# Sums of squares read by ScalarE's logarithm, and a new order of work on all engines

## The chip, the cores and the metric

One Trainium2 chip, with the same program on all 8 cores, each on its own slice of the 256 frequencies. The metric is the device time of the slowest core in microseconds.

## The reference

The input is `x` of shape (B=4, C=128, T=32, F=256). It goes through a norm over the channels, attention of the channels over the heads with a gate, a residual, a norm over time, and a mixture of 8 experts with a residual. In short:

```python
x = x + _L0_conv_ref(_ln_c(x), ...)          # norm over C, attention of C x C per head, gate
t = _to_tokens(x)
t = t + _L0_ffn_ref(_ln_t(t), ...)           # norm, three layers in 8 experts, routed sum
x = _from_tokens(t, x)

def _ln_c(v, eps=1e-06):
    m = jnp.mean(v, axis=1, keepdims=True)
    s = jnp.var(v, axis=1, keepdims=True)
    return (v - m) / jnp.sqrt(s + eps)

# experts (the BatchNorm has fixed mean and variance)
    h = jnp.einsum('bfd,edh->bfeh', x, W1) + b1
    h = jax.nn.relu(_bn(h, g1, be1, m1, v1))
    h = jnp.einsum('bfeh,ehk->bfek', h, W2) + b2
    h = jax.nn.relu(_bn(h, g2, be2, m2, v2))
    y = jnp.einsum('bfeh,ehd->bfed', h, Wo) + bo
    return jnp.einsum('bfed,fe->bfd', y, w)
```

## The kernel before

Each core reads all of `x` in 16 chunks through a ring of four, computes the first norm's statistics of each chunk (`stats`, `var`, `root`, `newton` or `pick`), and sums the normed input over time on TensorE (`sum`); from this come the attention and its values for the core's own 32 frequencies. The second norm follows (`x1`, `root_t`, `norm_t`), then 64 units (batch, expert, half of 512 columns) pass layer 1, layer 2 and layer 3, each as three fp32r matmuls of high and low parts. The route is a mean over the batches, so layer 3 starts only when the last batch's attention and logits are done; until then 36 units are stored after layer 2. Each engine runs its own steps in a fixed order, the places in `PLAN`, and waits on semaphores for the others. The steps `busy` are matmuls of 128x128 zeros that nothing reads.

Of the kernel before, what the change touches and what calls it, by code (L numbers as in the profile page):

```python
# [13 lines left out]
P = 128  # L14
# [33 lines left out]
STATS_PARTS = 4  # L48

# [31 lines left out]
    "busy": (0, 1, 2, 3, 4, 5, 6, 7, 8, 9, 10, 11, 12, 13, 14, 15, 16, 17, 18, 19, 20, 21, 22, 23, 24, 26, 27, 28, 29,  # L81
        30, 31, 32, 33, 34, 36, 37, 38, 39, 41, 42, 43, 44, 45, 46, 47, 48, 49, 52, 54, 55, 56, 57, 61, 64, 65, 66,
        67, 68, 69, 71, 72, 76, 78, 79, 80, 81, 82, 83, 85, 86, 89, 90, 91, 92, 94, 95, 96, 97, 99, 100, 101, 102,
        103, 106, 107, 108, 109, 110),
    "sum": (25, 35, 50, 51, 53, 73, 98, 117, 124, 132, 136, 139, 154, 162, 174, 179, 182),
    "wr_mean": (40,),
    "proj": (58, 127, 160, 198),
    "key_rows": (59, 135, 177, 211),
    "weights_T": (60, 63, 70, 74),
    "scores": (62, 130, 175, 201),  # L90
    "se1": (75, 140, 183, 216),
    "se2": (77, 142, 185, 217),
    "attn_T": (84, 146, 188, 221),
    "values": (87, 88, 150, 151, 190, 191, 223, 224),
    "x1_T": (93, 104, 153, 158, 193, 196, 226, 229),
    "xn_T": (105, 118, 163, 164, 202, 203, 236, 237),
# [3 lines left out]
    "logits": (113, 168, 206, 232),  # L100
# [3 lines left out]
    "logits_T": (120, 173, 209, 234),  # L104
    "route_T": (239,),
    "route_parts": (240, 241),
    "spread": (244, 245, 247, 248),
    "layer3_stored": (252, 254, 255, 260, 261, 265, 268, 270, 274, 275, 282, 283, 289, 290, 296, 298, 303, 307, 321,
        322, 324, 325, 327, 334, 341, 342, 343, 345, 346, 349, 350, 354, 357, 358, 360, 361),
    "layer3": (None,) * 36 + (256, 259, 262, 263, 269, 277, 279, 284, 294, 295, 299, 302, 304, 308, 311, 314, 317,  # L110
        320, 323, 331, 337, 347, 348, 352, 355, 362, 363, 364),
    "stats": (0, 1, 2, 3, 5, 6, 7, 8, None, 10, 11, 12, None, 13, 15, 16, 24, 25, 26, 28, 38, 39, 41, 42, 45, 47, 48,
        52, 56, 58, 59, 60, 61, 64, 65, 67, 68, 70, 74, 75, 76, 79, 81, 82, 83, 87, 88, 90, 96, 97, 100, 101, 102,
        104, 105, 110, 114, 116, 117, 118, 122, 124, 125, 126),
    "var": (4, 9, 14, 19, 20, 29, 44, 54, 62, 69, 78, 84, 93, 103, 113, 121, 128),
    "wr_centre": (17,),
    "prm_var": (18,),
    "newton": (21, 22),
    "centre": (23, 72, 109, 137),
    "k_copy": (27, 77, 115, 144),  # L120
    "top": (30, 31, 85, 86, 130, 131, 145, 146),
    "low_weights": (32, 34, 43, 51),
    "gate_sum": (33, 35, 89, 91, 132, 133, 151, 153),
    "se_in": (36, 92, 134, 154),
    "se_relu": (37, 95, 136, 155),
    "gate": (40, 98, 138, 157),
    "x1": (46, 50, 106, 108, 140, 141, 159, 160),
    "norm_t": (49, 55, 111, 143, 162),
    "xn_low": (53, 66, 119, 120, 147, 148, 167, 168),
# [4 lines left out]
    "logits_add": (73, 129, 150, 164),  # L134
    "low_bo": (161,),
    "route_shift": (165,),
    "route_share": (166,),
    "route_low": (170, 171),
    "stored_low_odd": (174, 180, 186, 189, 192, 199, 207, 213, 219, 225, 242, 245, 247, 262, 263, 266, 270, 275),
    "weigh": (None,) * 36 + (176, 177, 181, 182, 188, 193, 195, 200, 202, 209, 214, 215, 220, 224, 227, 230, 233, 236,  # L140
        239, 246, 250, 252, 256, 259, 265, 271, 274, 277),
    "low2": (None,) * 36 + (178, 179, 183, 184, 190, 196, 198, 203, 206, 212, 217, 218, 222, 226, 229, 232, 235, 238,
        241, 248, 253, 255, 258, 261, 267, 273, 276, 279),
    "add_experts": (205, 208, 243, 244, 268, 269, 278, 280),
    "column": (0,),
    "root": (1, 2, 6, 9, 10, 16, 24, 31, 38, 44, 50, 53, 60, 68, 83, 90, 94),
    "scalar_stats": (3, 4, 5, 7),
    "prm_root": (8,),
    "w1_sum": (11,),
    "scale_weights": (12, 14),  # L150
    "q_copy": (13, 47, 91, 114),
    "high_weights": (15, 17, 20, 21),
    "exp": (18, 19, 54, 56, 96, 98, 122, 126),
    "se_exp": (22, 61, 101, 131),
    "attn_T_copy": (23, 66, 104, 134),
    "x1_copy": (25, 28, 72, 76, 108, 111, 141, 142),
    "root_t": (26, 30, 75, 112, 143),
    "xn_rest": (27, 37, 79, 115, 147),
    "xn_copy": (29, 39, 81, 82, 117, 118, 151, 152),
# [3 lines left out]
    "logits_copy": (34, 87, 121, 146),  # L163
    "relu2": (35, 40, 43, 45, 49, 51, 55, 57, 62, 64, 67, 70, 73, 77, 80, 84, 88, 92, 95, 97, 102, 105, 107, 110, 116,
        123, 124, 128, 130, 136, 137, 140, 145, 154, 158, 164),
    "high_wo": (132,),
    "high_bo": (138,),
    "route_exp": (149,),
    "route_copy": (153,),
    "route_high": (155, 156),  # L170
    "spread_copy": (159, 160, 162, 163),
    "stored_high": (165, 166, 168, 171, 172, 177, 178, 179, 182, 183, 188, 189, 190, 195, 196, 200, 201, 205, 206,
        210, 213, 223, 224, 225, 226, 227, 234, 239, 240, 241, 243, 244, 246, 247, 250, 251),
    "high2": (None,) * 36 + (169, 170, 175, 176, 180, 185, 187, 192, 194, 199, 203, 204, 208, 211, 214, 216, 218, 220,
        222, 228, 231, 233, 236, 238, 245, 249, 252, 253),
    "pick": (0, 1, 2, None, None, 7, 8, 10, 13, 15, 17, 19, 21, 23, 27, 29, 31),
# [3 lines left out]
    "xn_first": (9, 11, 25, 34, 41),  # L180
    "low1_pool": (12, 14, 16, 18, 20, 22, 24, 26, 28, 30, 32, 33, 35, 36, 37, 39, 40, 42),
    "low_wo": (38,),
    "weigh_stored": (43, 44, 45, 48, 49, 50, 52, 53, 55, 56, 58, 59, 60, 63, 64, 65, 67, 68, 70, 71, 72, 74, 75, 76,
        77, 79, 80, 81, 82, 83, 84, 85, 87, 88, 90, 91),
    "stored_low_even": (46, 47, 51, 54, 57, 61, 62, 66, 69, 73, 78, 86, 89, 92, 93, 94, 95, 96),
}

VECTOR_STEPS = ("prm_var", "stats", "var", "newton", "centre", "k_copy", "top", "gate_sum", "se_in", "se_relu", "gate", "x1",
                "norm_t", "xn_low", "logits_add", "wr_centre", "low_weights", "low1", "weigh", "low2", "stored_low_odd", "route_shift",
                "route_share", "low_bo", "route_low", "add_experts")  # L190
POOL_STEPS = ("params", "params_w1", "scale_second", "pick", "xn_first", "low_wo", "low1_pool", "weigh_stored", "stored_low_even")
# [11 lines left out]
def build_program(bacc):  # L203
# [17 lines left out]
    with ctx:  # L221
# [54 lines left out]
        attn = sb("attn", [P, C])  # L276
        attn_T = sb("attn_T", [P, C])
        bn6_t = sb("bn6_t", [P, TQ // 2, 6])
        var_t = sb("var_t", [P, TQ])
        guess_t = sb("guess_t", [P, TQ])  # L280
        newton_t = sb("newton_t", [P, TQ])
        rstd_t = sb("rstd_t", [P, TQ])
# [1112 lines left out]
```

## Time and profile before

| | before |
|---|---|
| time, median of 2 (us) | 244.01 (243.91 to 244.12) |
| profiled execution, its own time (us) | 244.37 |
| its span, first to last instruction, slowest core (us) | 242.6 |
| PE / DVE / ACT / POOL busy (us) | 227.8 / 194.3 / 168.0 / 142.1 |
| chain of waits: PE / DVE / ACT / issue / DMA | 66% / 17% / 6% / 5% / 5% |
| matmuls on zeros (L954), busy on PE (us) | 26.8 |

The 40 slices of the span (6.07 us each), a digit being the tenths of a slice in which the engine was busy, and for PEclk the granted TensorE clock in tenths of full speed:

```profile
PE   8479999999999999999999998899999999999994
DVE  0484789999998999666656578499899899999983
ACT  2138884378688689996999899865575565667640
POOL 4144630437565736643432542999999999994520
PEclk9959999999999999999999999999999999999999
```

### The profile page before, as it was taken

The page shows a single profiled execution, that of the slowest core. Times are in us where ns is not written, and L with a number is a line of the kernel's source. Part 1 is how long each engine was busy: PE and PEld are TensorE (multiplying, and loading weights), DVE is VectorE, ACT ScalarE, POOL GpSimd, SP SyncE. Part 2 cuts the span into 40 slices and gives each one's busy share as a digit, 9 for nine tenths or more (in the row PEclk, how much of TensorE's full clock was granted, in tenths as well). Part 3 has the DMA queues.
Part 4 walks back from the last instruction along what each step waited for, and adds up shares of the span by engine and source line. Part 5 has one row for each costly group of instructions (what it writes and reads, how often), then busy time and mean ns, then how long its engine had stood idle before and what let it go on. Part 6 is the DMA issues. An engine that isn't in the chain of part 4 may idle for free.

```text
span 242.6 us, 5049 instructions; the slowest of 8 cores (240.0 to 242.6 us)
## 1 busy us (share of the span) xinstructions
PE 227.8 (94%) x1651; PEld 178.5 (74%) x1651; DVE 194.3 (80%) x508; ACT 168.0 (69%) x423; POOL 142.1 (59%) x190
## 2 busy tenths in 40 slices
PE   8479999999999999999999998899999999999994
PEld 8478788877677886778866874477687777788883
DVE  0484789999998999666656578499899899999983
ACT  2138884378688689996999899865575565667640
POOL 4144630437565736643432542999999999994520
PEclk9959999999999999999999999999999999999999
DMA  6999999544567455000110000885002000100022
GB/s 174 261 313 324 280 389 331 165 159 163 194 244 281 163 164 186 3 0 3 27 63 0 4 0 5 177 183 163 1 0 89 0 0 0 69 22 0 9 78 86
DMA packets 7489, 28.95 MB, mean 119 GB/s; under 512 B 976, under 2 KB 1064, under 8 KB 5544
## 3 DMA queue, kind: packets, MB, share of 16 engines
q1 hardware_dynamic: 7464, 28.64, 37.2%
q8 instruction: 13, 0.21, 0.4%
q14 instruction: 12, 0.10, 0.1%
HBM read 26.51 MB, written 2.13 MB: 118 GB/s over the span
## 4 chain that ended last, share of the span: by engine, by line
PE 66%; DVE 17%; ACT 6%; issue 5%; DMA 5%; SPq 0%; ACTq 0%; DVEq 0%
PE ps L746 6%; DVE bn L1159 6%; PE ps L725 6%; PE ps L749 5%; PE ps L747 5%; PE ps L728 5%; PE ps L726 5%; DMA ring<-x_pos 5%; PE ps L841 4%; PE ps L854 3%; PE ps L785 3%; PE ps L780 3%; PE ps L779 3%; PE ps L806 3%; PE ps L803 2%
## 5 line engine op out<-in xcount | busy, mean ns | idle before, releaser
L699 POOL TENSOR_TENSOR h<-h,w_buf 128x512 f32<-128x512 f32 x36 | 49.2, 1393 | 4.5 <-ACT w_buf L1120 4.5
L1159 DVE BATCH_NORM_STATS2 bn<-ring 128x6 f32<-128x256 f32 x124 | 43.1, 411 | 10.1 <-DMA ring<-x_pos 10.0
L692 POOL TENSOR_TENSOR h_lo<-h_raw,h_hi 128x512 fp32r<-128x512 f32 x18 | 23.1, 1283 | 26.8 <-ACT h_hi L1077 26.8
L1079 ACT ACTIVATE h_hi<-ps 128x512 fp32r<-128x512 f32 x46 | 27.5, 597 | 12.5 <-PE ps L749 10.3
L1319 DVE SCALAR_TENSOR_TENSOR h_lo<-ps,h_hi 128x512 fp32r<-128x512 f32 x46 | 31.2, 680 | 5.4 <-ACT h_hi L1079 5.3
L703 POOL TENSOR_TENSOR stored_lo<-h,stored_hi 128x512 fp32r<-128x512 f32 x18 | 25.3, 1408 | 8.9 <-ACT stored_hi L1096 8.7
L1089 ACT ACTIVATE h<-ps,prm 128x512 f32<-128x512 f32 x36 | 24.4, 686 | 6.3 <-PE ps L749 5.8
L1096 ACT ACTIVATE stored_hi<-h 128x512 fp32r<-128x512 f32 x36 | 22.4, 632 | 8.9 <-POOL h L699 4.7
L725 PE MATMUL ps<-xn_hi,w_hi 128*128 128x512 f32 x64 | 27.4, 429 | 0.9 <-DVE h_lo L1319 0.9
L746 PE MATMUL ps<-h_hi,w_hi 128*128 128x512 f32 x64 | 27.9, 436 | 0.1
L954 PE MATMUL ps<-zeros 128*128 128x128 f32 x176 | 26.8, 309 | 1.0 <-POOL zeros L644 1.0
L954 PEld LDWEIGHTS ps<-zeros 128*128 128x128 f32 x176 | 24.6, 220 | 2.2 <-issue 1.2
L749 PE MATMUL ps<-h_lo,w_hi 128*128 128x512 f32 x64 | 25.4, 397 | 0.3 <-DVE h_lo L1319 0.3
L728 PE MATMUL ps<-xn_lo,w_hi 128*128 128x512 f32 x64 | 25.4, 398 | 0.2 <-DVE xn_lo L1274 0.2
L726 PE MATMUL ps<-xn_hi,w_lo 128*128 128x512 f32 x64 | 25.2, 394 | 0.0
L747 PE MATMUL ps<-h_hi,w_lo 128*128 128x512 f32 x64 | 25.1, 392 | 0.0
L1324 DVE TENSOR_TENSOR stored_lo<-h,stored_hi 128x512 fp32r<-128x512 f32 x18 | 21.2, 1179 | 4.2 <-ACT stored_hi L1096 4.1
L841 PE MATMUL ps<-ring,pick 128*32 128x128 f32 x512 | 19.0, 288 | 5.5 <-POOL pick L674 5.1
L1101 ACT ACTIVATE h_hi<-ps 128x512 fp32r<-128x512 f32 x28 | 16.6, 598 | 9.7 <-DVE ps L1331 9.6
L549 POOL TENSOR_TENSOR newton<-var,guess 128x16 f32<-128x16 f32 x15 | 3.3, 221 | 33.6 <-ACT guess L969 33.6
L1331 DVE SCALAR_TENSOR_TENSOR ps<-ps,prm,w_buf 128x512 f32<-128x512 f32 x28 | 20.8, 750 | 2.0 <-PE ps L749 1.9
L841 PEld LDWEIGHTS ps<-ring,pick 128*32 128x32 f32 x512 | 14.0, 111 | 9.8 <-POOL pick L674 5.5
(159 smaller groups left out, 509.3 us busy)
## 6 DMA issues: line engine op xcount, KB each, us to landing
ring<-x_pos SPq DMA_DIRECT2D x15, 1024.0 KB, 6.7
w_buf<-route_rows SPq DMA_DIRECT2D x12, 256.0 KB, 9.5
x<-x_chan SPq DMA_DIRECT2D x4, 512.0 KB, 11.4
x_own<-x_own_in SPq DMA_DIRECT2D x4, 512.0 KB, 12.2
out<-x SPq DMA_DIRECT2D x8, 256.0 KB, 2.1
ring<-x_pos SPq DMA_DIRECT2D x2, 512.0 KB, 14.9
w_T_sb<-w_T SPq DMA_DIRECT2D x2, 512.0 KB, 15.6
wqk_sb<-wqk_T SPq DMA_DIRECT2D x1, 512.0 KB, 17.4
```

The costliest lines, as they stand in the source:

```text
L699: pool.tensor_tensor(h2[a][:], h2[a][:], w_buf[:, e, columns(j)], ALU.mult).then_inc(stored_weighed, 1)
L725: pe.matmul(z, w_hi[W1][:, e], xn_hi[b][:, columns(j)], start=True, stop=False)
L726: pe.matmul(z, w_lo[W1][:, e], xn_hi[b][:, columns(j)], start=False, stop=False)
L728: pe.matmul(z, w_hi[W1][:, e], xn_lo[b][:, columns(j)], start=False, stop=True).then_inc(z1_full, 1)
L746: pe.matmul(z, w_hi[W2][:, e], h1_hi[:, u % 2], start=True, stop=False)
L747: pe.matmul(z, w_lo[W2][:, e], h1_hi[:, u % 2], start=False, stop=False)
L749: pe.matmul(z, w_hi[W2][:, e], h1_lo[:, u % 2], start=False, stop=True).then_inc(z2_full, 1)
L841: mm = pe.matmul(ws_ps[quad:quad + HD, h // 4], pick[:, b % 2, h, j], chunk_view(k)[:, h, :, j], start=(q == 0 and j == 0 and h < 4), stop ...
L954: pe.matmul(ps[:, 2, 0:P], zeros[:], zeros[:], start=True, stop=True)
L1079: act.activation(h1_hi[:, b % 2], z, ACT.Relu).then_inc(h1_hi_ready, 1)
L1159: op = dve.bn_stats(bn6[:, n % 2, h], chunk_view(k)[:, h].rearrange("p c j -> p (c j)"))
L1319: dve.scalar_tensor_tensor(h1_lo[:, b % 2], ps[:, bank1(b)], 0.0, h1_hi[:, b % 2].bitcast(F32), ALU.max, ALU.subtract).then_inc(h1_lo_read ...
```

## The change

- The steps `var` (17, of the first norm), the same step inside `x1` (5, of the second norm) and `prm_var` leave VectorE. ScalarE's `Ln` reads the sums of squares that the statistics leave, with scale 1/C and the epsilon as a bias from a small table.
- The variance that the Newton step needs is made by GpSimd just before its steps (15 of 17 pieces), or folded into the three operations of the short form on VectorE.
- The buffer of the statistics has 3 slots instead of 2, and is free again when the Newton step is done, not when the variance is.
- All places in `PLAN` are new. Matmuls on zeros: 80 instead of 88; 39 instead of 25 stand before the first `sum`.

```diff
 PLAN = {
-    "busy": (0, 1, 2, ..., 23, 24, 26, ..., 108, 109, 110),
-    "sum": (25, 35, 50, 51, 53, 73, 98, 117, 124, 132, 136, 139, 154, 162, 174, 179, 182),
+    "busy": (0, 1, 2, ..., 37, 38, 40, ..., 97, 100, 102),
+    "sum": (39, 49, 62, 68, 69, 90, 99, 111, 115, 125, 130, 132, 147, 166, 167, 171, 172),
...
-    "layer1": (111, 112, 115, 116, ...
+    "layer1": (103, 104, 107, 109, ...
...
-        bn6 = sb("bn6", [P, 2, HEADS, 6])
+        bn6 = sb("bn6", [P, BN_SLOTS, HEADS, 6])
+        eps = sb("eps", [P, 3])
...
+        def squares(n, heads):
+            return bn6[:, n % BN_SLOTS, slice(*heads), 2:6:3]
+        def squares_t(tiles):
+            return bn6_t[:, tiles[0] // 2:tiles[1] // 2, 2:6:3]
+        def wait_stats(eng, n):
+            eng.wait_ge(bn_done, n + 1)
+            wait(eng, scalar_bn_done, sum(1 for k, h in SCALAR_STATS if piece_of(k, h) <= n))
...
-        def newton_short(eng, link, v, y, t, out_, signal):
-            link(eng.tensor_tensor(t, y, y, ALU.mult))
-            link(eng.scalar_tensor_tensor(t, v, -0.5, t, ALU.mult, ALU.mult))
+        def newton_short(eng, link, m2, small, y, t, out_, signal):
+            link(eng.scalar_tensor_tensor(t, y, -0.5 / C, y, ALU.mult, ALU.mult))
+            link(eng.scalar_tensor_tensor(t, m2, C * small, t, ALU.add, ALU.mult))
             eng.scalar_tensor_tensor(out_, t, 1.5, y, ALU.add, ALU.mult).then_inc(signal, 1)
...
                     if s == "pick":
...
+                        wait_stats(pool, b)
+                        link(pool.tensor_scalar(var[:, b % 2, heads], squares(b, PIECES[b][1]), 1.0 / C, LN_C_EPS,
+                                                ALU.mult, ALU.add))
                         pool.wait_ge(guess_ready, b + 1)
                         newton_step(pool, link, var[:, b % 2, heads], guess[:, b % 2, heads], newton[:, heads], own, rstd_ready)
...
-                def root(v, out_, signal):
+                def root(v, scale, small, out_, signal):
                     chained[0] += 1
-                    act.activation(out_, v, ACT.Ln).then_inc(act_chain, 1)
+                    act.activation(out_, v, ACT.Ln, scale=scale, bias=small).then_inc(act_chain, 1)
...
                     if s == "root":
-                        act.wait_ge(var_ready, b + 1)
+                        wait_stats(act, b)
                         wait_newton(act, b - 2)
                         heads = slice(*PIECES[b][1])
-                        root(var[:, b % 2, heads], guess[:, b % 2, heads], guess_ready)
+                        root(squares(b, PIECES[b][1]), 1.0 / C, eps_c, guess[:, b % 2, heads], guess_ready)
...
                     if s == "stats":
...
-                            wait(dve, var_ready, n - 1)
+                            wait_newton(dve, n - BN_SLOTS)
...
-                    if s == "var":
-                        dve.wait_ge(bn_done, b + 1)
-                        wait(dve, scalar_bn_done, sum(1 for k, h in SCALAR_STATS if piece_of(k, h) <= b))
-                        wait_newton(dve, b - 2)
-                        heads = slice(*PIECES[b][1])
-                        dve.tensor_scalar(var[:, b % 2, heads], bn6[:, b % 2, heads, 2:6:3],
-                                          1.0 / C, LN_C_EPS, ALU.mult, ALU.add).then_inc(var_ready, 1)
...
                     if s == "x1":
...
-                                dve.tensor_scalar(var_t[:, slice(*tiles)].rearrange(pair, j=2),
-                                                  bn6_t[:, tiles[0] // 2:tiles[1] // 2, 2:6:3], 1.0 / C, LN_T_EPS,
-                                                  ALU.mult, ALU.add).then_inc(var_t_ready, 1)
```

## Rows read from the trace of the kernel before

**Rows 1.** The chain that ended last: start us, us, what (L1167, L1255: variance)

```profile
21.79 1.53 issue
23.32 0.73 DVE var L1167
...
45.08 0.42 DVE var_t L1255
...
55.97 0.46 DVE var L1167
```

**Rows 2.** Groups between 30 and 62 us: count | busy us, mean ns | idle before

```profile
L1167 DVE TENSOR_SCALAR var<-bn 128x16 f32<-128x16 f32 x5 | 2.0, 394 | 0.0
```

**Rows 3.** Windows: length, busy us (instructions) of each engine, clock, DMA share, GB/s

```profile
130.00:150.00 20.00, 18.18 (x104) 13.57 (x104) 14.19 (x53) 18.35 (x43) 9.20 (x9) 1.00 0.01 3
150.00:170.00 20.00, 18.58 (x73) 12.79 (x72) 15.88 (x20) 14.20 (x26) 17.89 (x14) 1.00 0.69 159
...
190.00:210.00 20.00, 20.00 (x87) 15.75 (x86) 18.54 (x28) 12.32 (x21) 20.00 (x16) 1.00 0.00 0
```

More of the change, by code:

```diff
@@ L48 @@
 STATS_PARTS = 4
+BN_SLOTS = 3
 SCALAR_STATS = ((2, 0), (2, 1), (3, 0), (3, 1))
@@ L80 @@
 PLAN = {
[L81 to L84, printed above, removed]
-    "sum": (25, 35, 50, 51, 53, 73, 98, 117, 124, 132, 136, 139, 154, 162, 174, 179, 182),
-    "wr_mean": (40,),
@@ L87 @@
[L87 to L96, printed above, removed]
[3 rows of a table removed]
-    "logits": (113, 168, 206, 232),
[3 rows of a table removed]
-    "logits_T": (120, 173, 209, 234),
-    "route_T": (239,),
@@ L106 @@
[L106 to L114, printed above, removed]
@@ L115 @@
-    "var": (4, 9, 14, 19, 20, 29, 44, 54, 62, 69, 78, 84, 93, 103, 113, 121, 128),
-    "wr_centre": (17,),
[L117 to L127, printed above, removed]
@@ L128 @@
-    "norm_t": (49, 55, 111, 143, 162),
-    "xn_low": (53, 66, 119, 120, 147, 148, 167, 168),
[4 rows of a table removed]
[L134 to L147, printed above, removed]
+    "busy": (0, 1, 2, 3, 4, 5, 6, 7, 8, 9, 10, 11, 12, 13, 14, 15, 16, 17, 18, 19, 20, 21, 22, 23, 24, 25, 26, 27,
+        28, 29, 30, 31, 32, 33, 34, 35, 36, 37, 38, 40, 41, 42, 43, 44, 45, 46, 47, 48, 50, 51, 52, 53, 54, 55, 56,
+        57, 58, 59, 60, 61, 63, 64, 65, 66, 67, 71, 72, 73, 81, 82, 83, 84, 85, 86, 88, 95, 96, 97, 100, 102),
@@ new lines @@
+    "sum": (39, 49, 62, 68, 69, 90, 99, 111, 115, 125, 130, 132, 147, 166, 167, 171, 172),
+    "wr_mean": (70,),
+    "proj": (74, 120, 152, 184),
+    "key_rows": (78, 126, 168, 204),
+    "weights_T": (75, 76, 79, 80),
+    "scores": (77, 123, 165, 191),
+    "se1": (87, 131, 173, 208),
+    "se2": (89, 133, 175, 209),
+    "attn_T": (91, 136, 178, 212),
+    "values": (92, 93, 141, 142, 181, 183, 215, 217),
+    "x1_T": (94, 98, 144, 149, 186, 187, 220, 221),
+    "xn_T": (101, 117, 154, 155, 193, 195, 227, 228),
[3 rows of a table added]
@@ new lines @@
+    "logits": (105, 159, 200, 223),
[3 rows of a table added]
+    "logits_T": (108, 163, 202, 224),
+    "route_T": (230,),
+    "route_parts": (231, 232),
+    "spread": (235, 236, 239, 240),
+    "layer3_stored": (244, 245, 251, 252, 258, 259, 260, 268, 274, 275, 276, 281, 283, 284, 288, 289, 290, 300, 301,
+        312, 313, 326, 327, 331, 332, 333, 338, 339, 340, 341, 344, 345, 346, 352, 353, 354),
+    "layer3": (None,) * 36 + (246, 250, 256, 265, 266, 267, 273, 280, 285, 286, 287, 295, 296, 307, 308, 309, 314,
+        319, 320, 321, 325, 342, 343, 349, 350, 351, 355, 356),
@@ new lines @@
+    "stats": (0, 1, 2, 3, 4, 5, 6, 7, None, 8, 9, 10, None, 11, 12, 13, 18, 19, 20, 22, 30, 35, 36, 37, 41, 42, 43,
+        44, 47, 49, 50, 51, 53, 54, 55, 56, 57, 58, 59, 62, 63, 64, 68, 69, 72, 74, 75, 81, 82, 85, 86, 87, 88, 94,
+        95, 97, 98, 99, 100, 105, 106, 107, 108, 109),
+    "wr_centre": (17,),
+    "newton": (14, 15),
+    "centre": (16, 61, 92, 119),
+    "k_copy": (21, 67, 104, 125),
+    "top": (24, 25, 70, 73, 111, 113, 128, 129),
+    "low_weights": (23, 26, 32, 33),
+    "gate_sum": (27, 28, 76, 77, 114, 115, 134, 135),
@@ new lines @@
+    "se_in": (29, 78, 116, 136),
+    "se_relu": (31, 79, 118, 137),
+    "gate": (34, 83, 120, 139),
+    "x1": (38, 39, 89, 91, 122, 123, 141, 142),
+    "norm_t": (40, 46, 93, 124, 143),
+    "xn_low": (45, 71, 101, 102, 130, 131, 153, 154),
[4 rows of a table added]
+    "logits_add": (66, 110, 132, 145),
+    "low_bo": (159,),
+    "route_shift": (146,),
+    "route_share": (147,),
+    "route_low": (149, 150),
+    "stored_low_odd": (156, 163, 169, 176, 183, 190, 191, 195, 207, 218, 231, 235, 237, 244, 247, 250, 256, 257),
@@ new lines @@
+    "weigh": (None,) * 36 + (155, 157, 162, 164, 170, 171, 178, 179, 184, 186, 192, 193, 200, 201, 208, 210, 215,
+        216, 220, 226, 227, 233, 238, 239, 245, 246, 254, 255),
+    "low2": (None,) * 36 + (158, 160, 167, 168, 173, 174, 181, 182, 185, 187, 194, 196, 203, 205, 211, 212, 217, 222,
+        223, 228, 232, 236, 242, 243, 251, 252, 258, 259),
+    "add_experts": (197, 202, 224, 225, 253, 260, 261, 262),
+    "column": (1,),
+    "root": (0, 2, 5, 9, 10, 17, 24, 30, 37, 41, 48, 53, 61, 69, 83, 92, 93),
@@ L148 @@
+    "scalar_stats": (3, 4, 6, 7),
     "prm_root": (8,),
     "w1_sum": (11,),
[L150 to L159, printed above, removed]
[3 rows of a table removed]
-    "logits_copy": (34, 87, 121, 146),
@@ L164 @@
[L164 to L173, printed above, removed]
@@ L174 @@
-    "high2": (None,) * 36 + (169, 170, 175, 176, 180, 185, 187, 192, 194, 199, 203, 204, 208, 211, 214, 216, 218, 220,
-        222, 228, 231, 233, 236, 238, 245, 249, 252, 253),
-    "pick": (0, 1, 2, None, None, 7, 8, 10, 13, 15, 17, 19, 21, 23, 27, 29, 31),
+    "scale_weights": (12, 13),
+    "q_copy": (14, 49, 89, 107),
+    "high_weights": (15, 16, 20, 21),
+    "exp": (18, 19, 55, 56, 94, 95, 125, 126),
+    "se_exp": (22, 60, 100, 131),
+    "attn_T_copy": (23, 64, 102, 133),
+    "x1_copy": (25, 31, 72, 76, 109, 110, 141, 142),
@@ new lines @@
+    "root_t": (26, 27, 74, 108, 143),
+    "xn_rest": (28, 38, 79, 113, 146),
+    "xn_copy": (29, 50, 81, 82, 117, 118, 155, 159),
[3 rows of a table added]
+    "logits_copy": (34, 87, 123, 145),
+    "relu2": (35, 39, 43, 44, 46, 51, 54, 59, 62, 65, 68, 70, 73, 77, 80, 84, 88, 90, 98, 99, 103, 106, 112, 115,
+        119, 120, 122, 128, 130, 134, 137, 139, 144, 147, 156, 163),
+    "high_wo": (136,),
+    "high_bo": (150,),
+    "route_exp": (148,),
+    "route_copy": (151,),
+    "route_high": (153, 154),
+    "spread_copy": (157, 158, 162, 167),
@@ L177 @@
+    "stored_high": (164, 165, 166, 171, 176, 177, 178, 182, 184, 189, 190, 195, 196, 197, 198, 200, 203, 205, 206,
+        213, 214, 218, 227, 231, 232, 233, 237, 239, 240, 243, 244, 245, 246, 249, 250, 251),
+    "high2": (None,) * 36 + (169, 170, 174, 175, 181, 183, 187, 188, 191, 192, 201, 202, 207, 210, 212, 215, 219,
+        220, 223, 224, 228, 230, 236, 238, 247, 248, 252, 253),
+    "pick": (0, 1, 2, None, None, 7, 8, 10, 13, 15, 17, 19, 21, 26, 27, 29, 30),
     "params": (3,),
@@ L179 @@
     "scale_second": (5, 6),
[L180 to L185, printed above, removed]
+    "xn_first": (9, 11, 24, 34, 41),
+    "low1_pool": (12, 14, 16, 18, 20, 22, 23, 25, 28, 31, 32, 33, 35, 36, 37, 38, 40, 42),
+    "low_wo": (39,),
+    "weigh_stored": (43, 44, 45, 48, 49, 50, 51, 52, 55, 56, 57, 58, 61, 62, 63, 64, 66, 67, 70, 71, 72, 75, 76, 77,
+        78, 79, 80, 81, 82, 83, 84, 86, 88, 89, 90, 95),
+    "stored_low_even": (46, 47, 53, 54, 59, 60, 65, 68, 69, 73, 74, 85, 87, 91, 92, 93, 94, 96),
 }
-VECTOR_STEPS = ("prm_var", "stats", "var", "newton", "centre", "k_copy", "top", "gate_sum", "se_in", "se_relu", "gate", "x1",
+VECTOR_STEPS = ("stats", "newton", "centre", "k_copy", "top", "gate_sum", "se_in", "se_relu", "gate", "x1",
                 "norm_t", "xn_low", "logits_add", "wr_centre", "low_weights", "low1", "weigh", "low2", "stored_low_odd", "route_shift",
@@ L278, in build_program @@
         bn6_t = sb("bn6_t", [P, TQ // 2, 6])
-        var_t = sb("var_t", [P, TQ])
         guess_t = sb("guess_t", [P, TQ])
@@ L419, in build_program @@
         zeroed = sem("zeroed")
-        var_ready = sem("var_ready")
+        eps_ready = sem("eps_ready")
         guess_ready = sem("guess_ready")
         act_chain = sem("act_chain")
-        var_t_ready = sem("var_t_ready")
         guess_t_ready = sem("guess_t_ready")
-        prm_var_ready = sem("prm_var_ready")
         prm_guess_ready = sem("prm_guess_ready")
@@ L629, in fold_params @@
                     pool.wait_ge(table_loaded, 16)
+                    link(pool.tensor_scalar(prm_var_sb[:], prm_in[:, 3], BN_EPS, None, ALU.add))
                     pool.wait_ge(prm_guess_ready, 1)
@@ L642, in fold_w1_mean @@
                     pool.tensor_scalar(tmp_all[:, NORM1], tmp_all[:, NORM1], 1.0 / C, None, ALU.mult).then_inc(prm_ready, 1)
+                for i, small in enumerate((LN_C_EPS, LN_T_EPS, BN_EPS)):
+                    op = pool.memset(eps[:, i:i + 1], small)
+                op.then_inc(eps_ready, 1)
                 pool.memset(zeros[:], 0.0).then_inc(zeroed, 1)
@@ L962, in _ @@
                 chained = [0]
-                def root(v, out_, signal):
+                def root(v, scale, small, out_, signal):
                     chained[0] += 1
-                    act.activation(out_, v, ACT.Ln).then_inc(act_chain, 1)
+                    act.activation(out_, v, ACT.Ln, scale=scale, bias=small).then_inc(act_chain, 1)
                     act.wait_ge(act_chain, chained[0])
                     act.activation(out_, out_, ACT.Exp, scale=-0.5).then_inc(signal, 1)
+                eps_c, eps_t, eps_bn = (eps[:, i:i + 1] for i in range(3))
                 act.preload_act_table_set(LN_EXP_TABLES)
+                act.wait_ge(eps_ready, 1)
                 for s, b in in_order(SCALAR_STEPS):
@@ L977, in _ @@
                         act.wait_ge(x_signal(k, PIECES[n][1]), 16 if PIECES[n][1][0] else 16 * (k // RING + 1))
-                        wait(act, var_ready, n - 1)
+                        wait_newton(act, n - BN_SLOTS)
                         wait(act, scalar_bn_done, b)
@@ L987, in _ @@
                                                 bias=minus_mean[:, b, j:j + 1],
-                                                accum_out=bn6[:, n % 2, h, 2 + 3 * j:3 + 3 * j])
+                                                accum_out=bn6[:, n % BN_SLOTS, h, 2 + 3 * j:3 + 3 * j])
                         op.then_inc(scalar_bn_done, 1)
                     if s == "prm_root":
-                        act.wait_ge(prm_var_ready, 1)
-                        root(prm_var_sb[:], prm_guess_sb[:], prm_guess_ready)
+                        act.wait_ge(table_loaded, 16)
+                        root(prm_in[:, 3], 1.0, eps_bn, prm_guess_sb[:], prm_guess_ready)
                     if s == "w1_sum":
@@ L1049, in _ @@
                     if s == "root_t":
-                        act.wait_ge(var_t_ready, b + 1)
-                        part = slice(*NORMS[b][1])
-                        root(var_t[:, part], guess_t[:, part], guess_t_ready)
+                        at, tiles = NORMS[b]
+                        act.wait_ge(bn_t_done, HALVES * at + tiles[1] // (TQ // 2))
+                        if at:
+                            act.wait_ge(rstd_t_ready, b)
+                        root(squares_t(tiles), 1.0 / C, eps_t, guess_t[:, slice(*tiles)].rearrange("p (i j) -> p i j", j=2),
+                             guess_t_ready)
                     if s == "xn_rest":
@@ L1133, in _ @@
                     b, half = divmod(b, HALVES) if s in ("top", "gate_sum", "x1", "xn_low", "low_weights") else (b, None)
-                    if s == "prm_var":
-                        dve.wait_ge(table_loaded, 16)
-                        dve.tensor_scalar(prm_var_sb[:], prm_in[:, 3], BN_EPS, None, ALU.add).then_inc(prm_var_ready, 1)
                     if s == "low_weights":
@@ L1155, in _ @@
                             dve.wait_ge(x_signal(k, heads), 16 if heads[0] else 16 * (k // RING + 1))
-                            wait(dve, var_ready, n - 1)
+                            wait_newton(dve, n - BN_SLOTS)
                         for h in range(first, last):
                             if h in own:
-                                op = dve.bn_stats(bn6[:, n % 2, h], chunk_view(k)[:, h].rearrange("p c j -> p (c j)"))
+                                op = dve.bn_stats(bn6[:, n % BN_SLOTS, h], chunk_view(k)[:, h].rearrange("p c j -> p (c j)"))
                         if last == heads[1]:
                             op.then_inc(bn_done, 1)
-                    if s == "var":
-                        dve.wait_ge(bn_done, b + 1)
-                        wait(dve, scalar_bn_done, sum(1 for k, h in SCALAR_STATS if piece_of(k, h) <= b))
-                        wait_newton(dve, b - 2)
-                        heads = slice(*PIECES[b][1])
-                        dve.tensor_scalar(var[:, b % 2, heads], bn6[:, b % 2, heads, 2:6:3],
-                                          1.0 / C, LN_C_EPS, ALU.mult, ALU.add).then_inc(var_ready, 1)
                     if s == "newton":
@@ L1175, in _ @@
                         dve.wait_ge(guess_ready, at + 1)
-                        newton_short(dve, link, var[:, at % 2, heads], guess[:, at % 2, heads],
+                        newton_short(dve, link, squares(at, PIECES[at][1]), LN_C_EPS, guess[:, at % 2, heads],
                                      newton_vector[:, heads], own, rstd_vector_ready)
@@ L1250, in _ @@
                         op.then_inc(bn_t_done, 1)
-                        for n, (at, tiles) in enumerate(NORMS):
-                            if at == b and tiles[1] == (half + 1) * TQ // 2:
-                                dve.wait_ge(bn_t_done, HALVES * b + half + 1)
-                                wait(dve, rstd_t_ready, n)
-                                dve.tensor_scalar(var_t[:, slice(*tiles)].rearrange(pair, j=2),
-                                                  bn6_t[:, tiles[0] // 2:tiles[1] // 2, 2:6:3], 1.0 / C, LN_T_EPS,
-                                                  ALU.mult, ALU.add).then_inc(var_t_ready, 1)
                     if s == "norm_t":
@@ L1266, in _ @@
                             dve.wait_ge(logits_added, at)
-                        newton_short(dve, link, var_t[:, part], guess_t[:, part], newton_t[:, part], rstd_t[:, part], rstd_t_ready)
+                        newton_short(dve, link, squares_t(tiles), LN_T_EPS, guess_t[:, part].rearrange(pair, j=2),
+                                     newton_t[:, part].rearrange(pair, j=2), rstd_t[:, part].rearrange(pair, j=2), rstd_t_ready)
                         dve.wait_ge(rstd_t_ready, b + 1)
```

26 rows, old and new, of the table PLAN are left out of this document.

## The prediction

> Two limits act in turn. Up to about 60 us the chain of waits runs through statistics and other small steps on VectorE and ScalarE, while TensorE is kept busy largely by matmuls on zeros. From there on TensorE is full of real work: 20.00 us busy of 20.00 between 190 and 210 us, and only 18.18 and 18.58 of 20 between 130 and 170 us [rows 3].
>
> The change takes the variance steps off VectorE: 17 for the first norm and five for the second. Those on the path set when real TensorE work can start. Near 22 us the chain holds 1.53 us of issue time and then 0.73 us of variance work [rows 1]; ScalarE has just finished its own sums of squares, so its logarithm can now follow at once. I count 1.5 us of those 2.3, since other loads still arrive in these microseconds. From 30 to 62 us VectorE does five variance steps in 2.0 us [rows 2], two of which show up in the chain at 0.46 and, for the second norm, 0.42 us [rows 1]. VectorE has hardly a gap there, so I count another 2.0 us, less half for attention steps that wait on TensorE anyway: 1.0 us. The steps after 62 us save VectorE time that TensorE hides. The eight fillers fewer also lie ahead of layer 1 and free nothing later. The new places may close part of the 3.2 us of gaps between 130 and 170 us [rows 3]; I count 0.5 us. GpSimd's extra step before each Newton step runs beside ScalarE's logarithm and costs nothing. The sum is 3.0 us: 244.0 less 3.0 gives 241.0 us.
>
> The strongest way to the other side: every queue is ordered anew, and if two or three fixed places in the last batch's attention and routing come too early, the gaps between 130 and 170 us double, which eats the 2.5 us won earlier and more and gives 245 us.
>
> I expect 241.0 us, between 237.5 and 244.6 us. Faster by over 2% (below 239.1 us) 0.22, within 2% 0.72, slower by over 2% 0.06.

## The result and the profile after

| | before | after |
|---|---|---|
| time, median (us) | 244.14 | 242.82 |
| ratio to before | | 0.9934 (0.9912 to 0.9957) |
| profiled execution, its own time (us) | 244.37 | 241.40 |
| its span, slowest core (us) | 242.6 | 239.6 |
| PE / DVE / ACT / POOL busy (us) | 227.8 / 194.3 / 168.0 / 142.1 | 225.3 / 188.2 / 167.4 / 145.0 |
| matmuls on zeros, busy on PE (us) | 26.8 | 22.6 |

The time fell by 0.66%, about 1.6 us of 244.0. (The medians are those of all runs; the ratio and everything by core below leave out runs in which a die or a core was disturbed.) The profiled execution is one of the better ones and shows 3.0 us less. Its 40 slices, each 5.99 us, to be held against those of before:

```profile
PE   8969877989999999999999989989999999999994
DVE  0483789899897998886457664999977998999883
ACT  2159893478898799967999999866565655356850
POOL 4155540458665268544242644999799939969840
PEclk9999998899999999999999999999999999999998
```

TensorE is still nearly full from the tenth slice on. Of the variance steps [rows 1, 2] VectorE has none left, so no row of after answers to them; where the one at 23.32 us stood there is now ScalarE's logarithm. First ScalarE, then VectorE, in the timeline of after (start us, us, engine, line, operation, out<-in, and in brackets the idle time before and what ended it):

```profile
22.05 0.39 ACT L1004 ACTIVATE same<-ring,minus_mean 128x128 f32<-128x128 f32 x1
22.35 0.19 ACT L1004 ACTIVATION_READ_ACCUMULATOR same<-ring,minus_mean 128x1 f32 x1
22.44 0.29 ACT L983 ACTIVATE prm_guess_sb<-table_sb,eps 128x16 f32<-128x16 f32 x1
...
22.89 0.29 ACT L983 ACTIVATE guess<-bn,eps 128x8 f32<-128x8 f32 x1
...
23.45 0.22 DVE L565 SCALAR_TENSOR_TENSOR newton_vector<-guess 128x8 f32<-128x8 f32 x1 [3.06 <-ACT guess L985]
```

The sums of squares end at 22.54 us and the logarithm of the piece starts at 22.89, with only the logarithm and exponential of the BatchNorm's variances between. VectorE had nothing to do in this stretch but wait for ScalarE, 3.06 us. The windows that answer to [rows 3] (length, busy us and instructions of PE, PEld, DVE, ACT and POOL, granted clock, DMA share, GB/s), from after:

```profile
130.00:150.00 20.00, 19.01 (x106) 13.65 (x105) 11.68 (x38) 18.91 (x41) 10.86 (x11) 1.00 0.06 10
150.00:170.00 20.00, 18.73 (x77) 13.93 (x77) 19.36 (x28) 13.56 (x26) 19.90 (x15) 1.00 0.55 151
...
190.00:210.00 20.00, 20.00 (x87) 15.73 (x85) 18.86 (x30) 10.91 (x21) 15.84 (x13) 1.00 0.10 39
```

TensorE's gaps between 130 and 170 us went from 3.2 to 2.3 us in these two cores, the slowest of each execution. The most telling view is the plainest one, the spans by core. Before, the eight lay between 240.0 and 242.6 us in the profiled execution, at clocks of 0.985 to 0.993. After (span and mean granted clock of each core):

```profile
core 0: 237.1 us, clock 0.998
core 1: 239.6 us, clock 0.990
core 2: 236.7 us, clock 1.000
core 3: 239.3 us, clock 0.993
core 4: 239.4 us, clock 1.000
core 5: 236.6 us, clock 1.000
core 6: 239.5 us, clock 1.000
core 7: 237.3 us, clock 1.000
```

After, the cores stand in two groups, four near 237 and four near 239.5 us, and the clock does not tell them apart: cores 2, 4, 5 and 6 all had 1.000. Before, they stood in two groups as well, four near 240.3 and four near 242.0 us. In both kernels each group holds one core of every neighbouring pair (0 and 1, 2 and 3, and so on), so the change did not make the two groups; it widened their distance from 1.7 to 2.5 us. Over 18 runs the mean of the eight spans is 238.4 us, the fastest core 236.6 and the slowest 240.6. In nine such runs of before, on the chip of the first experiments, the three are 241.4, 240.4 and 242.9. So the mean core won 3.0 us and the fastest 3.8, but the slowest, which is the metric, only 2.3. Where both kernels were measured side by side, in the second measurement below, the three are 2.5, 3.3 and 1.9 us.

### The profile page after: what moved, and what is told of

The parts are those of the page before. It is cut to its first block, busy times and chain, and to the rows that moved or that the text cites. A ratio compares the mean times of both kernels' runs of the same rounds, so it can differ in the third digit from the quotient of the medians.

```text
span 239.6 us, 5024 instructions; the slowest of 8 cores (236.6 to 239.6 us)
## 1 busy us (share of the span) xinstructions
PE 225.3 (94%) x1635; PEld 176.6 (74%) x1635; DVE 188.2 (79%) x485; ACT 167.4 (70%) x423; POOL 145.0 (61%) x209
## 4 chain that ended last, share of the span: by engine, by line
PE 46%; POOL 23%; issue 8%; DMA 8%; ACT 6%; DVE 5%; SPq 2%; POOLq 0%; ACTq 0%; DVEq 0%
POOL h L715 18%; DMA w_T_sb<-w_T 8%; POOL stored_lo L719 5%; PE ps L762 5%; PE ps L857 4%; PE ps L741 4%; PE ps L744 4%; PE ps L765 4%; PE ps L742 4%; PE ps L763 4%; PE ps L912 3%; PE ps L870 2%; DVE bn L1177 1%; PE ps L924 1%; SPq L578 1%
## 5 line engine op out<-in xcount | busy, mean ns | idle before, releaser
L1177 DVE BATCH_NORM_STATS2 bn<-ring 128x6 f32<-128x256 f32 x124 | 42.4, 411 | 10.9 <-DMA ring<-x_pos 10.8
L715 POOL TENSOR_TENSOR h<-h,w_buf 128x512 f32<-128x512 f32 x36 | 48.4, 1373 | 2.7 <-ACT w_buf L1141 2.6
L1324 DVE SCALAR_TENSOR_TENSOR h_lo<-ps,h_hi 128x512 fp32r<-128x512 f32 x46 | 30.8, 682 | 15.2 <-ACT h_hi L1100 15.2
L708 POOL TENSOR_TENSOR h_lo<-h_raw,h_hi 128x512 fp32r<-128x512 f32 x18 | 23.1, 1282 | 29.3 <-ACT h_hi L1098 29.3
L1117 ACT ACTIVATE stored_hi<-h 128x512 fp32r<-128x512 f32 x36 | 21.6, 632 | 7.4 <-PE ps L801 4.2
L970 PE MATMUL ps<-zeros 128*128 128x128 f32 x160 | 22.6, 300 | 1.1 <-POOL zeros L657 1.1
L970 PEld LDWEIGHTS ps<-zeros 128*128 128x128 f32 x160 | 21.0, 212 | 1.9 <-POOL zeros L657 1.1
L1343 DVE SCALAR_TENSOR_TENSOR h_lo<-ps,h_hi 128x512 fp32r<-128x512 f32 x28 | 18.7, 683 | 3.4 <-ACT h_hi L1122 3.1
L1329 DVE TENSOR_TENSOR stored_lo<-h,stored_hi 128x512 fp32r<-128x512 f32 x18 | 19.3, 1081 | 1.5 <-ACT stored_hi L1117 1.5
L857 PE MATMUL ps<-ring,pick 128*32 128x128 f32 x512 | 17.7, 278 | 2.7 <-POOL pick L690 1.9
L857 PEld LDWEIGHTS ps<-ring,pick 128*32 128x32 f32 x512 | 13.5, 108 | 6.6 <-POOL pick L690 3.1
## 6 DMA issues: line engine op xcount, KB each, us to landing
x_own<-x_own_in SPq DMA_DIRECT2D x4, 512.0 KB, 11.3
```

The lines of the kernel that those rows point to most:

```text
L715: pool.tensor_tensor(h2[a][:], h2[a][:], w_buf[:, e, columns(j)], ALU.mult).then_inc(stored_weighed, 1)
L857: mm = pe.matmul(ws_ps[quad:quad + HD, h // 4], pick[:, b % 2, h, j], chunk_view(k)[:, h, :, j], start=(q == 0 and j == 0 and h < 4), stop ...
L970: pe.matmul(ps[:, 2, 0:P], zeros[:], zeros[:], start=True, stop=True)
L1177: op = dve.bn_stats(bn6[:, n % BN_SLOTS, h], chunk_view(k)[:, h].rearrange("p c j -> p (c j)"))
L1324: dve.scalar_tensor_tensor(h1_lo[:, b % 2], ps[:, bank1(b)], 0.0, h1_hi[:, b % 2].bitcast(F32), ALU.max, ALU.subtract).then_inc(h1_lo_read ...
```

## Why a variance step was dear

The typical variance step takes VectorE 174 ns, but the ones in the chain took 0.42 to 0.73 us there. The timeline of before shows why: each ended with an instruction of GpSimd that ran beside it.

```profile
22.97 1.05 POOL L674 TENSOR_TENSOR pick<-rstd,table_sb 128x512 f32<-128x512 f32 x1
23.04 0.19 ACT L986 ACTIVATION_READ_ACCUMULATOR same<-ring,minus_mean 128x1 f32 x1
23.14 0.20 ACT L967 ACTIVATE prm_guess_sb<-prm_var_sb 128x16 f32<-128x16 f32 x1
23.32 0.79 DVE L1167 TENSOR_SCALAR var<-bn 128x8 f32<-128x8 f32 x2 [1.53 <-issue]
...
44.43 1.04 POOL L674 TENSOR_TENSOR pick<-rstd,table_sb 128x512 f32<-128x512 f32 x1 [0.18 <-POOL rstd L552]
45.08 0.42 DVE L1255 TENSOR_SCALAR var_t<-bn_t 128x4 f32<-128x4 f32 x1
...
55.09 1.31 POOL L692 TENSOR_TENSOR h_lo<-h_raw,h_hi 128x512 fp32r<-128x512 f32 x1
55.88 0.55 DVE L1167 TENSOR_SCALAR var<-bn 128x16 f32<-128x16 f32 x1
...
59.75 1.29 POOL L692 TENSOR_TENSOR h_lo<-h_raw,h_hi 128x512 fp32r<-128x512 f32 x1 [0.50 <-ACT h_hi L1077]
60.16 0.93 DVE L1167 TENSOR_SCALAR var<-bn 128x16 f32<-128x16 f32 x1
```

22.97 + 1.05 = 24.02 and the two variance steps are through at 24.11; 44.43 + 1.04 = 45.47 against 45.50; 55.09 + 1.31 = 56.40 against 56.43; 59.75 + 1.29 = 61.04 against 61.09. The statistics beside them (BATCH_NORM_STATS2) keep their 0.40 to 0.43 us whatever GpSimd does. The Trainium skill, page "SBUF — State Buffer", section "Who interferes with whom", states that a `tensor_scalar` of VectorE can, in a mode that uses both of its ports, take the port pair it shares with GpSimd, and that whoever issues first keeps it for the whole instruction while the other is blocked. The trace agrees, in the four places above. In this core 7 of the 22 variance steps of the two norms are held in this way, for 2.5 us together beyond the usual 174 ns each. The change moved 15 of the steps to GpSimd itself, where they took 209 to 213 ns.

Where no long instruction of GpSimd runs beside them, the steps cost little. The kernel with the new places and the steps kept (below) shows that: there GpSimd's `pick` is over before the same two steps start, and they take 0.31 us together instead of 0.79 (core 5):

```profile
21.45 0.31 DVE L1167 TENSOR_SCALAR var<-bn 128x8 f32<-128x8 f32 x2 [2.29 <-issue]
```

From the end of ScalarE's last sum of squares to VectorE's first step on the sums (`mean_f`) it takes 3.55 to 3.57 us in that kernel, 4.15 to 4.18 in seven of the eight cores before, and 3.74 to 3.75 in all eight after. So what the change removes in this stretch is the time held up by GpSimd; the steps themselves were cheaper than what replaced them.

## The experiments

Mean, fastest and slowest core below are averages over as many runs as given, each run giving the mean, the least and the greatest of its eight spans.

| kernel | ratio to before (95%) | runs | mean core | fastest | slowest |
|---|---|---|---|---|---|
| before, beside "steps out, old order" | | 9 | 241.4 | 240.4 | 242.9 |
| before, beside "measured again" | | 11 | 241.4 | 240.4 | 243.1 |
| after | 0.9934 (0.9912 to 0.9957) | 18 | 238.4 | 236.6 | 240.6 |
| after, measured again | 0.9915 (0.9866 to 0.9965) | 6 | 238.9 | 237.0 | 241.2 |
| steps out, old order | 0.9919 (0.9897 to 0.9940) | 5 | 239.6 | 238.7 | 240.6 |
| steps kept, new order | 1.0130 (1.0097 to 1.0164) | 4 | 243.1 | 241.4 | 246.1 |
| after with 25 fillers ahead | 0.9943 (0.9904 to 0.9982) | 7 | 239.2 | 237.1 | 241.5 |
| steps out, old order, 39 fillers ahead | 0.9922 (0.9873 to 0.9971) | 4 | 239.9 | 238.6 | 241.4 |
| steps out, old order, 8 late fillers out | 0.9837 (0.9704 to 0.9971) | 2 | 239.5 | 238.7 | 240.7 |

The first chip gives three rows that were measured beside each other (before, steps out, after with 25 fillers), a second one gives before, after measured again, steps kept and 39 fillers ahead.

### Steps out, old order

```diff
 # the code of the kernel after, with its third slot of statistics
-PLAN = {...}   # the new places
+PLAN = {...}   # the places of the kernel before, without var and prm_var
```

> The variance steps are out as in the change, but every place is the old one (88 matmuls on zeros, 25 ahead of the first sum). Theory A (the new order gives most, by smaller TensorE gaps after the first layer-1 matmul; the steps give only an earlier start): layer 1 starts about 1 us earlier than in the kernel before, the stretch from there to the end stays at 192 us, and the ratio to before is 0.996 (0.994 to 0.998). Theory B (the freed VectorE time gives most, and the order little): the ratio is that of the whole change, 0.993 or below. Theory C (the old order can't use the freed time): 0.999 to 1.001.

The ratio was 0.9919, the whole gain of the change, which is what theory B forecast; theory A had put it at 0.996. The spans of the profiled execution, all within 1.8 us of each other:

```profile
core 0: 240.3 us, clock 0.993
core 1: 238.6 us, clock 0.986
core 2: 239.4 us, clock 0.990
core 3: 240.4 us, clock 0.986
core 4: 238.9 us, clock 1.000
core 5: 240.0 us, clock 0.992
core 6: 239.9 us, clock 0.986
core 7: 238.8 us, clock 0.986
```

VectorE's part of the chain of waits fell from between 37 and 40 us to between 15 and 18 us in every core. The first layer-1 matmul starts at 48.5 us in the mean of the cores (before 49.1), and from there to the end it takes 191.0 to 191.2 us in every core (before 191.8 to 192.9). In core 0 that second part is won by 66 us: the same layer-2 matmul comes 17.24 us after the first layer-1 matmul before, and 16.36 us after it now; 0.6 us of it are left at the end, and 0.8 to 1.9 us in the other cores. The longest of the variance steps (58.24 to 59.16 us in this core, 0.92 us) lies in this stretch, ahead of VectorE's `h_lo`; the starts of the two layer-2 units behind it, 3.93 us apart before, are 3.20 us apart now. Before, TensorE waited 0.3, 0.2 and 0.2 us for VectorE's x1, h1 and xn between 44 and 66 us of core 0; now its list of waits is empty between 44 and 112 us.

The third slot of the statistics is part of this kernel and was not run by itself. Ahead of the first sums it brought nothing that can be seen: ScalarE's last sum of squares ends at 21.8 us in the mean of the cores before and at 21.9 us here.

### Steps kept, new order

```diff
 # the code of the kernel before
-PLAN = {...}
+PLAN = {...}   # the new places
+PLAN["prm_var"] = (13.5,)
+PLAN["var"] = (3.5, 7.5, 11.5, 13.6, 13.7, 22.5, 37.5, ...)   # behind the last stats of each piece
-                                wait(dve, rstd_t_ready, n)
+                                wait(dve, rstd_t_ready, n if at else 0)
```

The last line loosens a wait in the second norm's first batch: with the wait as it was, the engines would wait for each other without end in the new places. The statistics have two slots as before.

> The kernel before with the new places alone: the variance steps stay on VectorE, each right behind the last statistics of its piece, two buffers of statistics as before, and one wait inside the second norm's step loosened for the new order. Theory E: the mean core is 1 to 1.5 us better than before (240.2 us) but the cores lie 4 us apart, so the slowest is at 242.2 to 242.9 and the ratio is 0.997 to 1.002. Rival F (the places and the freed steps need each other: each step put back in a filled order delays it): the mean core is no better than before, 241.4 or above, and the ratio 1.002 or more.

The mean core got worse, not better, so rival F holds: without the freed steps the new order costs 1.3%. The variance steps of the first norm took up to 1294 ns there, 348 to 371 ns in the mean of the 15 large ones, against 256 to 264 ns before. In core 5, one of the fastest, these are the three largest of TensorE's waits between 44 and 150 us (line, releaser, total us, times, longest); all eight add up to 6.3 us, against 2.2 us in the same core and stretch before:

```profile
PE ps L901 <- DVE x_pos L1244: 2.1, 2, 1.6
PE ps L746 <- ACT h L1089: 1.3, 2, 1.0
PE ps L728 <- DVE xn_lo L1274: 0.9, 2, 0.6
```

I put the steps in by rule, at the next free place. A plan laid out with them in mind may do better; that was not tried.

### The kernel after, measured again

Unchanged, beside the kernel with the steps kept.

> The kernel after, unchanged, as the yardstick of the two kernels beside it. Theory E (the new order makes the mean core faster but spreads the cores, so that the slowest, which is the metric, gains little): mean of the eight spans 238.4 us, slowest less fastest core 4.0 us, against 241.4 and 2.5 in the kernel before; ratio 0.993.

The spread came back: 4.1 us between the fastest and the slowest core, where the old order with the steps out has 1.9 (and 2.8 with 39 fillers ahead, measured beside this one). From the first layer-1 matmul to the end the eight cores of the profiled execution took 189.4 to 192.9 us. Core 0 (span 241.7 us) was the one with 192.9. Its waits of VectorE between 150 and 170 us, then those of core 7 (span 237.2 us):

```profile
DVE h_lo L1324 <- ACT h_hi L1100: 2.3, 1, 2.3
DVE ps L1336 <- DMA w_buf<-route_rows: 1.4, 1, 1.4
DVE ps L1336 <- PE ps L765: 0.8, 2, 0.6
DVE h_lo L1343 <- ACT h_hi L1122: 0.2, 1, 0.2
```

```profile
DVE ps L1336 <- PE ps L765: 0.4, 1, 0.4
DVE h_lo L1343 <- ACT h_hi L1122: 0.2, 1, 0.2
```

Core 0's first fresh units wait 1.4 us for the route's rows, which a DMA spreads over the partitions: from issue to landing they took 11.2 us in core 0 (median) and 7.1 us in core 7. TensorE's busy time in these 20 us shows the cost, core 0 and then core 7:

```profile
150.00:170.00 20.00, 17.67 (x72) 1.00 0.65 155
```

```profile
150.00:170.00 20.00, 18.96 (x79) 1.00 0.42 121
```

In the kernel after as first profiled, core 4 has the same wait with 0.8 us, and with 191.4 us the longest stretch behind layer 1. The new order with the steps kept has one of 2.4 us, in its slowest core (span 247.0 us), and with 25 fillers ahead one of 1.1 us, again in the core with the longest stretch behind layer 1. The old order with the steps out has no such wait in any of its cores in three traces: the first rows have landed 1.0 to 4.6 us before VectorE uses them, against 0.0 to 2.1 us in the four traces of the new order. In the old order the first fresh unit's layer 3 comes 9.3 us after the first copy of the route (core 0, 158.3 against 149.0 us), here 7.7 us where nothing is late (core 7, 152.7 against 145.0). The rest of the spread arises elsewhere: from VectorE's first step on the sums to the first layer-1 matmul it takes 22.6 us in seven of eight cores of the old order and 22.1 to 23.9 us in the new one; from the first layer-1 matmul to the last sum it takes 56.9 to 57.0 us in every core of the old order, and 54.9 to 56.2 us in the new one. And behind 150 us the chain of waits runs through GpSimd for 53 to 56 us in five of the eight late cores (the later one of each neighbouring pair) of the two traces of the kernel after, and in no core of before or of the old order with the steps out.

### After with 25 fillers ahead

```diff
+PLAN["busy"] = PLAN["busy"][:1] + (None,) * 14 + PLAN["busy"][15:]
```

> The kernel after with 14 of its 39 matmuls on zeros ahead of the first sum taken out, so 25 as in the kernel before. Theory D (the longer row of fillers keeps TensorE at its full clock between 10 and 20 us, and this is part of the gain): the granted clock there falls from 1.00 to between 0.66 and 0.83, the first sums take longer, layer 1 starts 0.5 to 1 us later, and the ratio to before rises by 0.002 to 0.004 over that of the kernel after (to 0.996). Rival (ScalarE's and VectorE's statistics set that stretch, and TensorE waits whatever its clock): the clock falls and the time stays within 0.1% of the kernel after, 0.993.

The clock did fall: between 10 and 20 us it was 0.66 or 0.83 in all cores, against 1.00 in the kernel after. The ratio rose by 0.0009, well inside its interval, and the mean core by 0.3 to 0.8 us, depending on which measurement of the kernel after is taken. That settles nothing, so the same row was put into the other order.

### Steps out, old order, 39 fillers ahead

```diff
 # old order, steps out
+PLAN["busy"] = PLAN["busy"][:25] + tuple(24 + i / 20 for i in range(1, 15)) + PLAN["busy"][25:]
```

> Variance steps out, every place the old one, but 39 instead of 25 matmuls on zeros ahead of the first sum. Theory D (the longer row of fillers holds TensorE's clock between 10 and 20 us and is worth 0.8 us to each core): the granted clock there is 1.00 in nearly all cores, the mean core is 238.8 us against 239.6 with 25 fillers, and with the old order's spread of 2 us the ratio is 0.988 to 0.990, better than the whole change. Rival (the fillers are worth nothing, and the 0.8 us between the kernels after with 39 and 25 is chance): mean core 239.6, ratio 0.992.

The clock between 10 and 20 us was 1.00 in all eight cores (0.66 or 0.83 in seven of eight with 25 fillers), and the time did not move: 0.9922 against 0.9919, mean core 239.9 against 239.6. Theory D falls for this order. ScalarE's last sum of squares ends at 21.9 us in the mean of the cores with either row of fillers, so TensorE's clock does not set the pace of that stretch; between 8 and 24 us VectorE waits 4.3 us for the ring's loads with 25 fillers (core 1) and 4.8 us with 39 (core 0).

### Steps out, old order, 8 late fillers out

```diff
 # old order, steps out
+PLAN["busy"] = tuple(None if p in (99, 100, 101, 102, 103, 106, 107, 108) else p for p in PLAN["busy"])
```

> Variance steps out, every place the old one, and 80 matmuls on zeros instead of 88: five between the attention's values of the first batch and the transposes of x1, three right ahead of the first layer-1 matmul are gone. Theory G (with the steps out, the chain from 45 us to the first layer-1 matmul runs through the matmuls on zeros, so they hold back what VectorE's freed time could give): the first layer-1 matmul starts 0.5 to 1.2 us earlier, the mean of the cores' spans is 238.6 to 239.1 us against 239.6 with 88, the cores stay within 2 us of each other, and the ratio to before is 0.986 to 0.989. Rival H (VectorE's own chain to the second norm still sets that start, and the fillers only sit in gaps): mean core 239.5 to 239.8, ratio 0.992; the further gain of the mean core in the kernel after then comes from behind the first layer-1 matmul.

With two runs to compare, the ratio says little: the slowest core of the kernel before lay at 244.6 us in the five runs beside it, against 242.9 and 243.1 in the two other measurements. The spans by core are steadier: mean 239.5 us against 239.6, so rival H holds. The first layer-1 matmul starts at 48.7 us in the mean of the cores against 48.5, so not earlier. What the fillers had covered is now a wait, here of core 0 between 36 and 112 us:

```profile
PE ps L922 <- DVE x_pos L1260: 1.2, 1, 1.2
PE ps L746 <- ACT xn_hi L1089: 0.4, 1, 0.4
```

## Why the prediction was right in its direction, and where its sum failed

I forecast 3.0 us less, 241.0 us, within 237.5 to 244.6. Measured were 0.66% less, about 242.4 us. It is faster as forecast, inside the range, and the size is about half.

The main cause of the gain is that the variance steps left VectorE. With them gone and every place of the old order kept, the ratio was 0.9919 (0.9897 to 0.9940), against 0.9934 (0.9912 to 0.9957) for the whole change, and VectorE's part of the chain of waits fell from 37 to 40 us to 15 to 18 us in every core. These steps were dear because those in the chain were held until an instruction of GpSimd beside them ended: the median one took 174 ns, the longest 925 ns, and two steps that took 0.79 us together took 0.31 in a kernel where GpSimd's instruction was over before them.

**The start of the real work, first term.** I had counted 1.5 us near 22 us, where the chain went from ScalarE's statistics to a variance step on VectorE and back. This is the term that I mis-sized most: it measured 0.4 us. From the end of ScalarE's last sum of squares to VectorE's first step on the sums it took 4.15 to 4.18 us in seven of the eight cores before, and 3.74 to 3.75 us in all eight after. The 1.53 us that the chain of before calls "issue", and that I took in part for time to be won, was VectorE's wait for those sums of squares: they end at 23.23 us and the step starts at 23.32. That wait stays, and is 3.06 us in the slowest core after. Only the time for which GpSimd held the step could be won (0.72 us instead of the usual 0.17), less what ScalarE's slower logarithm takes. Between the slowest cores of the two executions these sums start 1.1 us earlier, but 0.7 us of that is ScalarE's last sum of squares ending earlier in this one core (22.54 instead of 23.23 us); in the mean of the cores it ends at 21.8 us in both.

**Second term.** I had counted 1.0 us for five steps with 2.0 us between 30 and 62 us. (The step of 0.42 us that I counted among these five is one of the second norm, so a sixth.) With the steps out alone this term was too small rather than too large: from VectorE's first step on the sums to the first layer-1 matmul it takes 22.6 instead of 23.1 us, and another 0.9 us are won in the 17 us behind that matmul, where the longest step lay. That is 1.4 us. The two terms together, 2.5 us by my sum, measured 1.8 us in the mean core (239.6 against 241.4 us).

**"The steps after 62 us save time that TensorE hides."** That was right. With the steps out alone the stretch from the first layer-1 matmul to the end shrank from 192.1 to 191.1 us (mean of the cores), and in every core 0.9 us of it was won within 17 us of that matmul, by about 66 us; in seven of the eight cores no more than 0.2 us came later.

**"The eight fillers fewer free nothing later."** Right: taking eight late fillers out of the old order moved the mean core from 239.6 to 239.5 us. Nor did 14 more ahead of the first sum bring anything there (239.9 us), though they held the granted clock between 10 and 20 us at 1.00 where it had been at 0.66 or 0.83.

**The gaps between 130 and 170 us.** I counted 0.5 us from the new order, and the slowest cores before and after show 1.0 (3.24 to 2.26 us of gaps). By core they fell from between 3.2 and 3.5 us to between 2.0 and 2.3 in seven of eight cores; the eighth, whose VectorE waited for a late DMA, kept 3.1. With the steps out alone they stayed at 3.3 to 3.5 us, so this part did come from the new order. The term was too small rather than too large.

**GpSimd's extra step costs nothing.** This held where it mattered and not everywhere. The step takes 0.21 us, and in the six pieces ahead of 50 us GpSimd still waits 0.4 us or more for ScalarE's two functions when it is through (0.45 and 0.43 us at 15.37 and 19.39 us). In seven of the nine later pieces it does not run beside them: ScalarE's result lies there already, and GpSimd's next step starts 0.1 us after this one, so it lengthens GpSimd's own work. What that costs was not isolated.

**What the sum did not contain.** It treated the eight cores as one. The mean core did win 2.5 to 3.0 us, in two measurements (241.4 to 238.9 and to 238.4 us), about what I had added up. That the total fits is in part luck, as the first term was 1.1 us too large and the others too small. With the steps out in the old order it had won 1.8; the other 0.7 to 1.2 came with the new order. But the new order also set the cores further apart: 4.0 us from the fastest to the slowest, against 2.5 us before and 1.9 us in the old order with the steps out (2.8 with 39 matmuls on zeros ahead). The slowest core ended at 240.6 us with the old order, and at 240.6 and 241.2 us with the new one; on the one chip where both orders were measured with 39 matmuls ahead, it was 241.4 with the old and 241.2 with the new. So by the metric no gain of the new order was measured; the intervals of the ratios leave room for about 1 us either way. In part this is shown: in each of the four traces of the new order (the kernel after twice, with fewer matmuls on zeros ahead, and with the variance steps kept) the core with the longest stretch behind layer 1 has VectorE waiting for the route's rows from a DMA, 0.8, 1.4, 1.1 and 2.4 us; the old order uses them about 1.5 us later and did not wait in any core of four traces. The new order also takes 22.1 to 23.9 us from VectorE's first step on the sums to the first layer-1 matmul, where the old takes 22.6 in seven of eight cores, and 54.9 to 56.2 us from the first layer-1 matmul to the last sum, depending on the core, where the old takes 57.0 in all of them; which wait makes these parts of the spread was not isolated. No run gave the rows more time with the rest of the new order kept, so that the whole spread comes from tight places that meet late loads is likely but not shown.

**The way to the other side** that I named, places that come too early and double the gaps between 130 and 170 us, did not happen: they shrank. A near relative of it did: the new places with the variance steps kept on VectorE took 1.3% more than before. There I had put the steps in by rule, at the next free place, so it is this placing that lost, and a better one was not tried.

## What to carry to other kernels

Look for small VectorE instructions that take several times their usual span and end together with a GpSimd instruction; taking them off can be worth more than their typical time. Before counting a gap in front of such a step as time to be won, look for what the step waits for. When a program runs on several cores, add up the terms for the slowest core and look at all spans: a tighter order that makes the mean core faster can give it all back if it leaves less room for loads whose landing differs from core to core. And test a new order against the old one with the same instructions; here the new order made the fastest core 1.6 us faster than the old one, with the variance steps out in both, and no gain showed in the metric.

## What the runs showed of the hardware that was not expected

- ScalarE's logarithm on the strided sums of squares, with a scale and a bias from a column, took 0.29 to 0.32 us, where the one on the dense variances took 0.19 to 0.22. Most of this is the bias column and not the stride: the logarithm of the BatchNorm's variances reads 16 dense numbers in both kernels, and took 0.20 us without the column and 0.29 with it.
- The landing of the same broadcast DMA (12 loads of 256 KB written, from one row each) took 7.1 us in one core and 11.2 us in another in the same execution. Nor is this of the new kernel: in the trace of before and in both of the kernel after, the median is 6.3 to 7.9 us in one core of each neighbouring pair and 9.3 to 11.3 us in the other, and the latter is each time the later of the two. Why was not isolated.
- TensorE's granted clock between 10 and 20 us was 0.66 or 0.83 with 25 matmuls on zeros ahead of the first sum, in 29 of 32 cores of four traces, and 1.00 with 39 in all 32 cores of four, in both orders; in the old order the time was the same.
